# Sixteen-head attention: bias added on VectorE, norms on ScalarE, spreads by row group, masks placed earlier

### Which function is being tuned?

```python
# third layer, second half: self-attention
h = x + attention(layer_norm(x, ln1_w, ln1_b), w_qkv, b_qkv, w_o, b_o)   # x: here the normed x
# fourth layer: cross-attention (q: the normed x; k, v: the context of 120 rows)
qp, kp, vp = q @ wq_w.T + wq_b, k @ wk_w.T + wk_b, v @ wv_w.T + wv_b
qh, kh, vh = ...                                     # [B, 16, S, 8]
alpha = einsum('bhqd,bhkd->bhqk', qh, kh)
alpha = where(mask, -100000.0, alpha)
x = einsum('bhqk,bhkd->bhqd', softmax(alpha, -1), vh)
return x.transpose(0, 2, 1, 3).reshape(B, Sq, D) @ wo_w.T + wo_b
```

### Which lines change?

In all three layers the output bias is added by VectorE to the row that the attention's result is later added to (in F2 to the normed residual), in steps 0, 2, 4 and 6; the bias matmul and the chain that prepared its operand go. In F2 the norm of the next turn's rows moves from VectorE to ScalarE, with a shift of minus mean times scale. In X3 the heads of a group become neighbours: sixteen DMAs at the start of the expert layer before it reorder `spread`, each group's spread matmul reads 32 rows in place of 128, and two groups are issued together, into two banks, ahead of the values' product; the order of the projections changes with it. In X3 both pairs of mask matmuls move ahead of the transposes of the step.

```diff
+def neighbours_together(c, eng):
+
+    at, width = SMALL["spread"]
+    part = lambda ap: ap.rearrange("d (w g j x) -> d w g j x", w=4, g=GROUPS, j=GROUPS)
+    for g in range(GROUPS):
+        rows = slice(32 * g, 32 * g + 32)
+        for w in range(4):
+            eng.dma_start(part(c.w("spread"))[rows, w, g, :, :], part(c.ins["small"][:, at:at + width])[rows, w, :, g, :]
+                          ).then_inc(c.spread_in, 16)
...
+        neighbours = mask == "pairs"
+        PAIRS = {2: (Q[0], Q[1]), 3: (Q[2], Q[3]), 5: (K[0], K[1]), 6: (K[2], K[3])} if neighbours else {}
+        if neighbours:
+            LEAD = (X_T, None, None, Q[1], Q[3], None, K[1], K[3])
+            TRAIL = (QUERIES, KEYS_, Q[0], Q[2], VALUES, K[0], K[2], None)
+            IN_SIDE, IN_PROJ = [X_T, KEYS_, Q[0], Q[2], K[0], K[2]], [QUERIES, Q[1], Q[3], VALUES, K[1], K[3]]
...
+            def norm(slot, b):
+                at = (slot.s + 1) * QUAD + b
+                if b == 0:
+                    act.wait_ge(projected.sem, projected.at(slot.s, nth(X_T, slot)))
+                    if slot.s == 1:
+                        act.wait_ge(shift_made, 1)
+                nc.scalar.activation(xn[:, b, :], c.X[:, at, :], ACT.Identity, scale=rstd_twice[:, at:at + 1],
+                                     bias=shift[:, at:at + 1]).then_inc(normed.sem, 1)
...
                     item_read(slot, slot.trail(t))
+                    if own and slot.norms and 3 <= t < 3 + QUAD:
+                        norm(slot, t - 3)
...
+                nc.vector.scalar_tensor_tensor(out=shift, in0=c.stat[:, :, 0], scalar=-1.0, in1=rstd_twice[:, :],
+                                               op0=ALU.mult, op1=ALU.mult).then_inc(shift_made, 1)
...
+            def add_bias(slot, b):
+
+                if own:
+                    dve.wait_ge(normed_again.sem, slot.at(normed_again, b))
+                Xb = normed_once[:, slot.place(0), b, :] if own else c.X[:, slot.turn * QUAD + b, :]
+                nc.vector.tensor_tensor(Xb, Xb, c.w(n + "_bo"), ALU.add).then_inc(biased.sem, 1)
...
-                        nc.vector.tensor_tensor(out[:, b % 2, half * HALF:(half + 1) * HALF, :], by_head[:, :, 0:DH],
-                                                rcp[:, u % 2, :].unsqueeze(2).broadcast_to([S, HALF, DH]), ALU.mult
-                                                ).then_inc(out_made.sem, 1)
+                        to = (out[:, b % 2, :, :].rearrange("q (g j) d -> q j g d", g=GROUPS) if neighbours
+                              else out[:, b % 2, :, :].rearrange("q (j g) d -> q j g d", g=GROUPS))
+                        nc.vector.tensor_tensor(
+                            to[:, 2 * half:2 * half + 2, :, :],
+                            by_head[:, :, 0:DH].rearrange("q (i g) d -> q i g d", g=GROUPS),
+                            rcp[:, u % 2, :].rearrange("q (i g) -> q i g", g=GROUPS).unsqueeze(3).broadcast_to([S, 2, GROUPS, DH]),
+                            ALU.mult).then_inc(out_made.sem, 1)
                     done = slot.batch(t, 7)
...
-                    if slot.norms and 3 <= t < 3 + QUAD:
+                    if slot.norms and not own and 3 <= t < 3 + QUAD:
                         if t == 3:
                             dve.wait_ge(projected.sem, projected.at(slot.s, nth(X_T, slot)))
                         norm(slot.s + 1, t - 3)
                     if slot.project and own and t % 2 == 1:
                         norm_once(slot, t // 2)
+                    if slot.attend and t % 2 == 0:
+                        add_bias(slot, t // 2)
...
-            def output_bias():
-                parts, rest, bo = bo_work[:, 0:3, :], bo_rest[:, :], c.w(n + "_bo", 3)
...
+            def spread_made(slot, items):
+
+                k = 0 if items[0] in Q else 1
+                width = QUAD * NK if k else TOK
+                for item in items:
+                    bank_free(slot, item)
+                pe.wait_ge(low_made.sem, low_made.at(slot.s, nth_whole(KEYS_ if k else QUERIES, slot)))
+                if slot is FIRST and k == 1 and neighbours:
+                    pe.wait_ge(c.spread_in, 16 * 4 * GROUPS)
+                if slot is FIRST and Q[1] in items:
+                    pe.wait_ge(v_made.sem, v_made.at(0, 0))
+                for half in range(2):
+                    for item in items:
+                        g = item[1]
+                        rows = slice(32 * g, 32 * g + 32) if neighbours else slice(0, D)
+                        last = nc.tensor.matmul(place_of(item, slot)[:, 0:width], spread[rows, 2 * k + half, g, :],
+                                                halves[rows, k, half, 0:width], start=(half == 0), stop=(half == 1))
+                        if half == 1:
+                            last.then_inc(projected.sem, 1)
...
-                        nc.tensor.matmul(RESULT, outT[:, b % 2, :], c.w(n + "_wo"), start=True, stop=False)
-                        if slot.s == 1 and b == 0:
-                            pe.wait_ge(bo_made, 1)
-                        nc.tensor.matmul(RESULT, c.ones16[0:3, :], bo_parts[:, :], start=False, stop=True
-                                         ).then_inc(o_done.sem, 1)
-                    if slot.lead(t):
+                        nc.tensor.matmul(RESULT, outT[:, b % 2, :], c.w(n + "_wo"), start=True, stop=True).then_inc(o_done.sem, 1)
+                    if slot.lead(t) and slot.lead(t) not in NEXT_TO_ANOTHER:
                         item_made(slot, slot.lead(t))
+                    u = t - 2
+                    if mask == "pairs" and slot.runs(u):
+                        pe.wait_ge(exped.sem, slot.at(exped, u - 1))
+                        at = (slot.turn * QUAD + u // 2) * NK
+                        for i in range(2):
+                            nc.tensor.matmul(ST_BANKS[0:NK, i * 512:(i + 1) * 512].rearrange("k (g q) -> k g q", g=GROUPS),
+                                             shut[:, at:at + NK], c.ident16[:, :].unsqueeze(1).broadcast_to([S, GROUPS, S]),
+                                             start=True, stop=False, skip_group_check=True)
+                    if mask == "pairs" and slot.runs(t):
+                        if t == 0 and slot.s == 1:
+                            pe.wait_ge(mask_made, 1)
+                        pe.wait_ge(maxed.sem, slot.at(maxed, t - 1))
+                        at = (slot.turn * QUAD + t // 2) * NK
+                        for i in range(2):
+                            nc.tensor.matmul(S_BANKS[:, i * 512:i * 512 + GROUPS * NK].rearrange("q (g k) -> q g k", g=GROUPS),
+                                             c.ident16[:, :], shut[:, at:at + NK].unsqueeze(1).broadcast_to([S, GROUPS, NK]),
+                                             start=True, stop=False, skip_group_check=True)
...
-                    u = t - 2
-                    if mask == "pairs" and slot.runs(u):
-                        pe.wait_ge(exped.sem, slot.at(exped, u - 1))
-                        at = (slot.turn * QUAD + u // 2) * NK
-                        for i in range(2):
-                            nc.tensor.matmul(ST_BANKS[0:NK, i * 512:(i + 1) * 512].rearrange("k (g q) -> k g q", g=GROUPS),
-                                             shut[:, at:at + NK], c.ident16[:, :].unsqueeze(1).broadcast_to([S, GROUPS, S]),
-                                             start=True, stop=False, skip_group_check=True)
...
+                    if slot.project and t in PAIRS:
+                        spread_made(slot, PAIRS[t])
                     u = t - 3
...
-            for item in FIRST_ORDER:
+            for item in FIRST_ORDER if not neighbours else (X_T, KEYS_, QUERIES, VALUES):
                 item_made(FIRST, item)
+            for group in (K, Q[0:2], Q[2:4]) if neighbours else ():
+                spread_made(FIRST, group)
             slots(run)
```

More of the change, by code:

```diff
@@ L108, in __init__ @@
         self.results = nc.dram_tensor("results", (2 * B * S, D), F32).ap()
+        self.spread_in = ctx.enter_context(nc.semaphore("spread_in"))
         self.rest_in = ctx.enter_context(nc.semaphore("rest_in"))
@@ L1025, in _ @@
         def _(sp):
+            neighbours_together(c, sp)
             sp.wait_ge(tables_made, 1)
@@ L1668, in many_heads @@
         rstd_twice = sb("rstd_twice", [S, B]) if own else c.rstd
+        shift = c.norm_work[:, 0, :]
         keysT = xnT if own else sb("ctxT", [D, QUAD * KEYS])
@@ L1677, in many_heads @@
         rcp = sb("rcp", [S, 2, HALF])
-        bo_work, bo_rest, bo_parts = sb("bo_work", [3, 3, D], BF16), sb("bo_rest", [3, D]), sb("bo_parts", [3, D], BF16)
         out, outT = sb("out", [S, 2, HEADS, DH]), sb("outT", [D, 2, S])
@@ L1690, in many_heads @@
         shifted, rooted = sem("shifted"), sem("rooted")
-        rooted_twice = sem("rooted_twice")
+        rooted_twice, shift_made = sem("rooted_twice"), sem("shift_made")
         mask_in, mask_made, v_ready = sem("mask_in"), sem("mask_made"), sem("v_ready")
```

(70 more changed lines are left out.)

### What did one profiled run look like?

One profiled execution on the slowest core, in us unless ns is written; L12 is line 12 of the kernel. 1 busy time (PEld: TensorE's weight loads), 2 busy tenths in 40 slices (PEclk: granted clock), 3 DMA queues, 4 the chain that ended last, 5 costly groups with the idle time before them and its releaser, 6 DMA issues. The chain is left out here.

```text
span 1965.0 us, 47525 instructions
## 1 busy us (share of the span) xinstructions
PE 1564.3 (80%) x17091; PEld 1013.5 (52%) x17098; DVE 1476.6 (75%) x3615; ACT 1191.9 (61%) x2318; POOL 148.8 (8%) x164
## 2 busy tenths in 40 slices
PE   6779999999999755078999899973199569999465
PEld 4546666666665532035666466653088436665233
DVE  6778777787787668877777689966299676666678
ACT  4565555555555538847777587752089556665376
POOL 0000000000000000000000000006656400000000
PEclk9879999999999868589999899985599889999755
DMA  7249600000000200000012000001122310000000
GB/s 281 50 99 200 95 0 0 0 0 0 0 0 0 76 6 1 0 7 17 13 30 71 1 3 3 2 2 44 60 65 78 106 44 12 7 12 2 1 12 32
DMA packets 74972, 70.26 MB, mean 36 GB/s; under 512 B 8672, under 2 KB 65890, under 8 KB 74411
## 3 DMA queue, kind: packets, MB, share of 16 engines
q1 hardware_dynamic: 70063, 57.47, 12.0%
q0 software_dynamic: 4544, 8.47, 1.3%
q10 hardware_dynamic: 192, 1.98, 0.2%
HBM read 40.16 MB, written 28.66 MB: 35 GB/s over the span
## 5 line engine op out<-in xcount | busy, mean ns | idle before, releaser
L917 PE MATMUL banks<-E_XT,arena 128*128 (+1 forms) x1536 | 374.5, 380 | 7.8 <-ACTq L837 7.8
L847 ACT ACTIVATE E_H<-E_h 128x512 f16<-128x512 f32 x256 | 161.3, 630 | 225.0 <-DVE E_h L875 225.0
L875 DVE SCALAR_TENSOR_TENSOR E_h<-banks,E_act_out 128x512 f32<-128x512 f32 x256 | 176.3, 689 | 108.5 <-ACT E_act_out L856 104.4
L937 PEld LDWEIGHTS banks<-arena,E_H 128*128 128x128 f16 x3072 | 186.7, 98 | 76.2 <-DVE E_H L881 30.8
L937 PE MATMUL banks<-arena,E_H 128*128 128x128 f16 x3072 | 213.4, 219 | 8.3 <-DVE E_H L881 8.3
L917 PEld LDWEIGHTS banks<-E_XT,arena 128*128 128x128 f16 x1536 | 140.0, 98 | 130.3 <-ACTq L837 7.9
L1978 DVE TENSOR_REDUCE X_neg_max<-banks 128x8 f32<-128x960 f32 x128 | 148.0, 1157 | 45.9 <-PE banks L2159 45.6
L881 DVE SCALAR_TENSOR_TENSOR E_H<-E_h,E_H 128x512 f16<-128x512 f32 x256 | 174.4, 681 | 0.0
L856 ACT ACTIVATE E_act_out<-banks 128x512 f32<-128x512 f32 x256 | 148.4, 580 | 0.0
L1885 ACT ACTIVATE X_PT<-banks 120x1024 f32<-120x1024 f32 x64 | 65.6, 1025 | 56.1 <-PE banks L2178 56.0
L1631 PE MATMUL banks<-wide,G_WT_down 128*128 128x512 f32 x48 | 23.6, 633 | 80.2 <-DVE wide L1586 80.2
(11 more groups left out here) (412 smaller groups left out, 3566.0 us busy)
## 6 DMA issues: line engine op xcount, KB each, us to landing
by_expert<-wide SPq DMA_DIRECT2D x1, 16770.0 KB, 95.5
E_xt<-by_expert SPq DMA_DIRECT2D x39, 130.0 KB, 2.2
wide<-results SPq DMA_DIRECT2D x8, 512.0 KB, 4.8
L_ctxT<-in_ctxT SPq DMA_DIRECT2D x16, 240.0 KB, 3.1
X_ctxT<-in_ctxT SPq DMA_DIRECT2D x16, 240.0 KB, 2.6
X<-in_x SPq DMA_DIRECT2D x4, 512.0 KB, 4.8
arena<-in_L_ffn_w_gate SPq DMA_DIRECT2D x8, 256.0 KB, 3.6
arena<-in_L_ffn_w_up SPq DMA_DIRECT2D x8, 256.0 KB, 4.0
```

Of the source, the lines that this page charges most:

```text
L847: nc.scalar.activation(H[:, u % 2, 0, :], h[:, u % 2, :], ACT.Copy, scale=H_UP).then_inc(h_high.sem, 1)
L875: nc.vector.scalar_tensor_tensor(out=h[:, t % 2, :], in0=c.bank[2 + t % 2][:, :], scalar=1 / (X_UP * W_UP), in1=act_out[:, t % 2, :], op0= ...
L917: last = nc.tensor.matmul(bank[:, :], W[:, e, w_part, at:at + 128], XT[:, x_part, bass.ds(turn.i * TOK, TOK)], start=(k == 0), stop=(k == 2))
L937: last = nc.tensor.matmul(c.bank[6 + e % 2][:, b * D:(b + 1) * D], H[:, u % 2, h_part, b * S:(b + 1) * S], W[:, e % E, w_part, D_COLS + f ...
```

### What were the times without the change?

| | us |
|---|---|
| median of three runs | 1969.22 (1969.1 to 1972.97) |
| the profiled execution | 1966.78, span 1965.0 |
| TensorE busy | 1564.3 (80%) |
| VectorE busy | 1476.6 (75%) |
| ScalarE busy | 1191.9 (61%) |
| exponentials of X2 | from 896.9 to 1090.7 |
| exponentials of F2 | from 1122.4 to 1306.5 |
| exponentials of X3 | from 1602.2 to 1830.6 |

### What was expected?

It took VectorE and TensorE as near their limit in self-attention and TensorE as the last layer's bound. Self-attention -1.5, first layer -4, setup -3, last layer +4 made about -5 us, so 1964 us, 8 in 10 between 1944 and 1980.

### Did it help?

Faster: a run takes 1.3% less time than it did.

| | before | after |
|---|---|---|
| median, us | 1971.02 (1969.1 to 1974.31, 5 runs) | 1946.49 (1941.69 to 1951.82, 5 runs) |
| ratio | 1 | 0.9872, 95% interval 0.9851 to 0.9893 |
| profiled execution, us (span) | 1966.78 (1965.0) | 1951.82 (1949.9) |
| X2: exponentials, start of the first to start of the last | 193.80 | 191.88 |
| F2: the same | 184.10 | 182.34 |

The account below looks back on a forecast made before the run.

Parts of the forecast that it names:

- The step that failed: Last layer: with the mask matmuls moved, TensorE waits an estimated 0.3 us a step for ScalarE's copy of the turned maxima.
- 4 us slower: Last layer's term in the sum, +4 us: what TensorE saves there is mostly lost to the copy's latency.
- The forecast of 3.4 to 3.7 us from one exponential to the next: Last layer, one step after the change: 3.4 to 3.7 us counted, against about 3.6 before.
- The overlap: Last layer: two spreads of 32 rows in different row groups overlap, sixteen per turn shrinking from about 4 us to 2.
- the forecast of 4 us: First of the three layers: the bias matmul goes, at most 32 x 0.225 = 7 us; 4 counted.
- 1 to 2 us: Self-attention layer's gain: VectorE loses norms (9.5 us) and gains bias adds (8.8 us); TensorE loses the bias matmul.
- The setup: Short setup chain of the bias, gone from all three layers: an estimated 3 us saved.

### Why was the prediction right in its direction and too small?

The forecast was about 5 us faster, likeliest 1964 us; it is 24.5 us faster, 1946.49. The direction and the range (1944 to 1980) held, the range by 2.5 us: two of the five runs lie below it. One step was wrong, and it made the last layer slower where it became some 14 us faster; that the total still fell inside is owed to the width of the range, not to the working. Three terms were too small.

**The main cause.** The largest single part is the output bias that left TensorE. With that part alone in the kernel before (the matmul and the chain that prepared its operand gone), it took 1956.1 us, 15.5 below before; with the bias put back on TensorE and all the rest of the change in place it took 1970.3, level with before. In X2 and X3 TensorE is busy nearly all the time (before, 166.73 of 172 us in X3, and in X2 156.87 of 165 us, the first busy time in the row below), and the matmul of three rows stands with the output projection on the path from one exponential to the next: without it the mask starts 0.22 us after the projection's start, with it 0.47. In X3's last turn, where nothing else differs, a step with the bias took 3.44 us and one without 3.14.

```profile
925.00:1090.00 165.00, 156.87 (x2707) 103.21 (x2703) 126.11 (x356) 124.70 (x250) 0.00 (x0) 1.00 0.12 35
```

Over the whole kernel the other parts are smaller, and the parts don't add up, since each uncovers what the next one hides. The bias shows it: with the masks at their old place, those steps of the last turn took 3.39 to 3.51 us with the bias matmul and without it; its 0.30 us came only with the masks placed earlier. Undone alone in the changed kernel they lengthen a turn by: the bias 0.50 in X2, 0.26 in F2 and 1.19 in X3; the spreads' overlap 1.39 in X3; the masks' place 0.60 in X3; the norms on ScalarE 0.45 to 0.6 in F2. In X3, where the overlap is the largest part, that is 3.18 us for a gain of 2.07.

**The step that failed: "TensorE waits an estimated 0.3 us a step"** for ScalarE's copy of the turned maxima once the masks no longer cover it, so that what TensorE saves in X3 "is mostly lost to that latency", 4 us slower. That wait all but doesn't exist. The code says it: the transposed scores that a step issues are those of two steps back in the index, and the copy that they wait for was made a step before the one running now. The trace after shows it: those matmuls start 0.25 us before the copy made in the same step begins. Only the values' product, behind them, waits for that copy, and in X3's window from 1631 to 1803 us after, TensorE's waits were these (total us, times, longest):

```profile
PE banks L2113 <- ACT X_KS L1885: 2.6, 6, 0.4
PE banks L2161 <- ACT X_PT L1917: 1.8, 7, 0.6
PE banks L2113 <- ACT X_QS L1885: 1.7, 6, 0.3
PE banks L2255 <- ACT X_negT L1906: 0.2, 1, 0.2
```

The last row is the copy: 0.2 us once in some 50 steps, where 0.3 us in each was forecast. The loop from one exponential to the next goes through the banks of the transposed scores (the next mask opens them), not through that copy; before, it also went through the eviction of the values' product, 0.38 us, since the turn of that product stood ahead of the masks. With the masks ahead, the eviction lies under them, and in the last turn, where nothing is projected for a next one, the steps fell from 3.39 and 3.51 us to 3.14 and 3.22. X3's exponentials took 214.80 us in place of 228.42: 13.6 us faster, where 4 slower was forecast. The forecast of 3.4 to 3.7 us from one exponential to the next even held, at its low end (a turn of 27.51 makes 3.44); it was set against about 3.6 before, where a turn of 29.58 makes 3.70. A latency chain drawn from a timeline needs the index of each wait, not only the order of the rows.

**The spreads.** The overlap came as forecast: 0.57 us for four matmuls in place of 1.04. What was mis-sized is what it is worth: 1.39 us a turn, and it was counted as lost. The Trainium skill, page "TensorE: Matmul & The Clock Gate", section "The mechanism", says that matmuls on different row groups of the array run at the same time; the trace agrees, with 0.57 us for four matmuls on two row groups, 1.04 for four that read all 128 rows.

**The bias in X3** has no term of its own in the sum: 0.83 us a turn alone (29.58 to 28.75), 6.6 us in eight turns. In X2 the forecast of 4 us is what the turns show (0.50 x 8 = 4.0), which is luck: 7 us was reckoned, and no row gave the 4. The stretch of exponentials there fell by 1.9 us, as its first turn after ran at a lower clock (25.85 us in place of 24.70).

**F2** was put at 1 to 2 us because VectorE's work hardly moves; the turn fell by 0.47, 3.8 us in eight. (The stretch fell by 1.8 us, inside the forecast, but its first turn after took 25.48 us at a lower clock, before 24.17.) With the bias alone the turn stayed at 23.59 of 23.61: VectorE's adds (285 ns, near the 274 assumed) take back what TensorE saves, and TensorE waited 2.8 us of 138 for VectorE's low parts of the maxima, which it did not before. The norms on ScalarE bring the rest, though each takes 529 ns there and 341 on VectorE: ScalarE had the room, 115.88 busy of 138 us after.

**The setup** was put at 3 us, with no row for it. Running the chain again in the changed kernel cost 7.5 us in the medians, of which the traces show about 3.

**What stays open.** By its turns the kernel with only the bias put back should be 8.7 us faster than before ((0.21 + 0.88) x 8); the medians are level. Its trace shows some of the loss: two turns of X2 took 27.85 and 26.53 us in place of 24.96, with a granted clock of 0.97 over X2's 925 to 1090 us, and X3's start to the first exponential took 21.55 us in place of 19.89. Two other kernels show such a fall in the same stretch, the changed one with only the setup chain run again (0.98) and the one before with the bias alone moved (0.99); before, after and the other three have 1.00. Whether it comes oftener in some of them, one trace of each can't say, and it wasn't tried. Nor were the spreads or the masks tried alone in the kernel before, so what each is worth without the others is not shown.

### What carries over to other kernels?

A small matmul that only adds a constant is not free where TensorE sets the loop: here, by the turns, 0.12 us each in X2, at most 0.07 in F2 and 0.2 to 0.3 in X3, 32 times in each, and an add of 285 ns on an engine with slack was the better place. Put first, in an engine's order of instructions, the work whose inputs are ready, and let the wait for another engine's copy fall under it. And before a wait is priced, read from the semaphore's index which step's result it asks for.

### What did the runs show of the hardware?

Shorter spreads at X3's start did not make the start shorter, and the granted clock there was lower. Here are X3's starts, from the reciprocal of the norm to the first exponential, before and then after (the third number from the right is the granted clock):

```profile
1582.00:1602.00 20.00, 16.41 (x102) 7.27 (x100) 14.92 (x32) 10.30 (x18) 0.00 (x0) 0.94 0.14 46
```

```profile
1581.00:1601.00 20.00, 16.55 (x101) 7.59 (x99) 13.62 (x26) 10.09 (x18) 0.00 (x0) 0.76 0.14 43
```

All sixteen spreads of the start took 1.2 us after (0.58 and 0.62, with all four row groups at work for the keys) and 3.9 before (1.79 and 2.14). TensorE then sat idle for 1.73 us until VectorE's norms came, and the two mask matmuls a little behind it took 1.01 us where they take 0.57 at full clock: from 1591 to 1597 us the granted clock was 0.50, the lower of its two levels, 1.2 GHz. The start took 20.18 us after and 19.89 before. The other traces go the same way. Over this start the granted clock was 0.76 to 0.81 in all six kernels with the new spreads, and 0.95 and 0.93 in the two with the old ones. Without the setup chain of the bias the start took 19.59 to 20.40 us with the new spreads and 18.53 with the old; with that chain 21.24 and 21.55 with the new and 19.89 with the old. That the shorter work is what lowers the clock is the likely reading; no run changed that work by itself.

An ACTIVATE of 128 x 128 with its scale and its bias read from SBUF took ScalarE 482 ns at the least and 514 in the median (all 24 of F2), a plain copy of that size from PSUM 277. By the Trainium skill, page "ScalarE: Activation LUTs", section "What ACT_TABLE_LOAD costs", each such operand adds about 93 ns to 186 + 0.833 ns per element, which gives an estimate of 479; the fastest one here agrees, the median is 35 ns longer.
